# Shifted score pairs 0 and 1 and their exponentials placed between the two projections of a pipelined attention round

### Which function is being tuned?

```python
q = proj(query, Wq, bq); k = proj(key, Wk, bk); v = proj(value, Wv, bv)   # per head
scores = jnp.einsum('bhqd,bhkd->bhqk', q, k) / jnp.sqrt(hd)
# layer 0: where(mask, scores, -inf); layer 1: scores - decay * |i - j|; layer 2: neither
attn = softmax(scores, axis=-1)
ctx = jnp.einsum('bhqk,bhkd->bhqd', attn, v)
out = ctx @ Wo + bo
```

### What was edited?

On TensorE projection 1 is issued behind shifted pairs 0 and 1. On ScalarE exponentials 0 and 1 are issued between the two projections' reads, the high parts behind both reads and ahead of exponential 2, and the middle parts behind exponential 3. This applies to rounds that have both a batch to project and a batch to shift; the other rounds keep their order.

```diff
+                def exponential(pr):
+
+                    act.wait_ge(p_st, 8 * t.n + pr + 1)
+                    wait(act, p_pv, QUADS * t.n + pr // 2 - 1)
+                    nc.scalar.activation(PT[pr % 4].rearrange("p h a t -> p (h a t)"),
+                                         PTT[pr % 2][:, :, :].rearrange("p h k -> p (h k)"), ACT.Exp).then_inc(a_exp, 1)
...
                     for i, w in enumerate(projections(la)):
                         if i == 1:
+                            if lc is not None:
+                                exponential(0)
+                                exponential(1)
                             act.wait_ge(p_a, 4 * q.n + 3)
...
+                    high_parts()
                     if lc is None:
-                        high_parts()
                         middle_parts()
                 if lc is not None:
-                    for pr in range(NH // 2):
...
-                        if pr == 0 and la is not None:
-                            high_parts()
-                        if pr == 2 and la is not None:
+                    for pr in range(0 if la is None else 2, NH // 2):
+                        exponential(pr)
+                        if pr == 3 and la is not None:
                             middle_parts()
...
                 if la is not None:
                     wait(pe, v_bank, before)
                     project(q, la, 0)
-                    project(q, la, 1)
                 if lc is not None:
                     pe.wait_ge(s_nml[t.par], 16 * (t.m + 1))
                     shifted(t, lc, 0)
                     shifted(t, lc, 1)
+                if la is not None:
+                    project(q, la, 1)
+                if lc is not None:
                     for pr in range(NH // 2):
```

### What does the profiler show before the change?

The page is one execution under the profiler, slowest core; times in us unless marked ns, Lnnn a source line. Parts: engine busy times, 40 slices in busy tenths (PEclk is TensorE's granted clock), DMA queues, the critical chain, the costliest instruction groups (busy, mean ns, idle before and its releaser), DMA issues.

```text
span 1258.2 us, 18559 instructions
## 1 busy us (share of the span) xinstructions
PE 1091.7 (87%) x6616; PEld 734.5 (58%) x6616; DVE 595.6 (47%) x2176; ACT 415.3 (33%) x576; POOL 404.0 (32%) x352
## 2 busy tenths in 40 slices
PE   3699998837999999979999999889887289999995
PEld 3356565424666688846666666556553146666665
DVE  4677876563000000266777766878775701111111
ACT  2254444312222211324443445544543032222220
POOL 4353433005143444322211223323320141344433
PEclk9699999867999999979999999999988589999998
DMA  6734554422144333462343322345362032434421
GB/s 178 194 90 132 139 138 115 147 63 72 58 153 149 125 126 101 121 160 86 110 113 108 78 77 77 102 123 132 93 177 86 30 96 68 142 126 120 135 80 39
DMA packets 94640, 140.29 MB, mean 111 GB/s; under 512 B 17560, under 2 KB 74719, under 8 KB 94548
## 3 DMA queue, kind: packets, MB, share of 16 engines
q1 hardware_dynamic: 85332, 114.52, 31.8%
q0 software_dynamic: 9216, 24.58, 6.3%
HBM read 103.41 MB, written 35.66 MB: 111 GB/s over the span
## 4 chain that ended last, share of the span: by engine, by line
PE 70%; DVE 13%; issue 6%; ACT 4%; DMA 4%; POOL 1%; SPq 1%; POOLq 0%; DVEq 0%; ACTq 0%
PE PTT L1684 18%; PE PS L1699 8%; PE PO L1536 8%; PE PS L1477 6%; PE PTT L1521 5%; DVE JUNK L1175 4%; PE PS L1500 4%; PE PM L1699 4%; PE PO L1699 4%; PE PS L1485 3%; PE PM L1561 3%; ACT XINT L870 2%; PE PTT L1519 2%; PE PTT L1526 2%; DVE MX L1170 2%
## 5 line engine op out<-in xcount | busy, mean ns | idle before, releaser
L1684 PE MATMUL PTT<-YALL,WREG 128*128 128x512 f32 (+1 forms) x576 | 227.9, 555 | 3.7 <-issue 2.9
L870 ACT ACTIVATE XINT<-PTT 128x1024 f32<-128x1024 f32 x192 | 191.4, 1025 | 109.4 <-PE PTT L1521 74.7
L1500 PE MATMUL PS<-STK 96*128 96x256 bf16 x768 | 144.1, 290 | 47.2 <-DVE MX L1175 28.0
L1684 PEld LDWEIGHTS PTT<-YALL,WREG 128*128 128x128 f32 x576 | 111.1, 194 | 112.0 <-issue 108.2
L649 POOL TENSOR_TENSOR RSTD<-VE,POWH 128x2 f32<-128x2 f32 x48 | 34.4, 716 | 392.2 <-DVE VE L1010 391.9
L1521 PE MATMUL PTT<-STK 99*128 99x256 bf16 (+1 forms) x768 | 142.0, 284 | 20.6 <-ACT XINT L870 15.5
L1500 PEld LDWEIGHTS PS<-STK 96*128 96x128 bf16 x768 | 58.6, 101 | 128.7 <-DVE MX L1175 62.4
L1699 PE MATMUL PS<-WREG,STK 128*128 128x256 f32 x512 | 113.0, 379 | 0.0
L1521 PEld LDWEIGHTS PTT<-STK 99*128 99x128 bf16 (+1 forms) x768 | 74.6, 101 | 59.4 <-ACT XINT L870 26.0
L1175 DVE CUSTOM_DVE_ANT_0 JUNK<-PS,XINT 128x256 bf16<-128x256 f32 x256 | 94.2, 418 | 31.2 <-PE PS L1500 29.5
L1699 PEld LDWEIGHTS PS<-WREG,STK 128*128 128x128 f32 x512 | 97.4, 190 | 18.2 <-issue 5.7
(11 more groups left out here) (195 smaller groups left out, 1613.2 us busy)
## 6 DMA issues: line engine op xcount, KB each, us to landing
WREG<-in_w SPq DMA_DIRECT2D x32, 1024.0 KB, 6.2
query_key_parts<-QKP SPq DMA_DIRECT2D x24, 768.0 KB, 3.7
STK<-query_key_parts SPq DMA_DIRECT2D x96, 192.0 KB, 3.5
STK<-query_key_parts SPq DMA_DIRECT2D x96, 128.0 KB, 3.5
STK<-query_key_parts SPq DMA_DIRECT2D x96, 64.0 KB, 3.8
YALL<-in_ctxT SPq DMA_DIRECT2D x16, 256.0 KB, 3.1
WQKV<-in_wqkv SPq DMA_DIRECT2D x3, 768.0 KB, 5.1
Xall<-in_x SPq DMA_DIRECT2D x8, 256.0 KB, 6.7
```

What stands on the lines that cost most here:

```text
L870: nc.scalar.activation(PT[pr % 4].rearrange("p h a t -> p (h a t)"), PTT[pr % 2][:, :, :].rearrange("p h k -> p (h k)"), ACT.Exp).then_inc ...
L1500: ins = mm(bk[:, h * T:(h + 1) * T], QS[q.par][0:KSTK, 2 * hp + h, a * P:(a + 1) * P], KS[q.par][0:KSTK, 2 * hp + h, :], start=True, stop= ...
L1684: ins = mm(PTT[k % 4 // 2][:, k % 2, 0:cols.stop - cols.start], W1[par][:, c, f * P:(f + 1) * P], ZT[par][:, c, cols], start=(c == 0), sto ...
```

### What were the times without the change?

| what | value |
|---|---|
| median time | 1256.94 us |
| the profiled execution: its time, its span | 1260.48 us, 1258.2 us |
| PE (TensorE) busy | 1091.7 us, 87% |
| DVE (VectorE) busy | 595.6 us, 47% |
| ACT (ScalarE) busy | 415.3 us, 33% |
| POOL (GpSimd) busy | 404.0 us, 32% |
| mean granted TensorE clock | 0.936 of full speed |
| chain that ended last, by engine | PE 70%, DVE 13%, issue 6%, ACT 4%, DMA 4% |

### What was predicted before the run?

TensorE was taken to set the pace in attention rounds, so its idle time counts. Layer 2 gains 5.5 us, layer 0 gains 1.2, layer 1 pays 3.2: about 3.5 saved, 1253.5 us, 8 in 10 between 1246 and 1260.5.

### Did it help?

| what | before | after |
|---|---|---|
| median time | 1257.31 us (4 runs) | 1273.6 us (4 runs, 1272.34 to 1274.26) |
| the profiled execution: its time, its span | 1260.48 us, 1258.2 us | 1272.34 us, 1270.1 us |
| PE busy | 1091.7 us | 1088.2 us |
| mean granted TensorE clock | 0.936 | 0.936 |

A forecast was written before the change was run, and what follows sets the result against it.

The forecast's parts named there:

- Both waits should go, and no new ones come: Layer 2 rounds: TensorE's waits for exponentials at pairs 2 and 3 (0.75 and 0.71 us) vanish, with no new ones.
- The half clock behind the two waits: Layer 2: the granted clock, half for about 3 us behind these waits, recovers in some rounds; about 0.5 us back each.
- Layer 2 gains: Six layer 2 rounds: gain 1.46 us, pay 0.6, about 0.5 back from the clock; about 0.9 each, 5.5 us.
- Layer 1 only pays: Eight layer 1 rounds: longer shifted pairs already hide the exponentials, so they lose 0.4 us each, 3.2 us.
- About 0.5 us of new idle time falls in each changed round: TensorE's wait for the maxima's DMA: some 2.2 us, of which projection 0 alone covers 1.7; slightly more behind queued row stores.
- Layer 0 gains 1.2 us: Six layer 0 rounds: lose smaller waits, an estimated 0.8 us each, and pay 0.6; 1.2 us gained.
- Rounds without projections: Four rounds where TensorE waits some 2.2 us for the maxima's DMA, behind the output projection alone; no change in them was forecast.
- The way to the slower side: Maxima's DMA a microsecond later, VectorE's chain passing on delays: 20 rounds at 1.5 us less 9 gained, 1262 us or so.

### Why was the prediction wrong?

The prediction was 1253.5 us, faster; the time was 1273.6 us, slower by 1.33%, outside the range of 1246 to 1260.5.

The main cause: the small DMA of 24 KB that brings the negated row maxima to the shifted scores landed late, because two large stores were moved beside it. Projection 1 now stands behind the wait for this DMA and behind two shifted pairs, so the high parts, and with them parking, stack reads and row stores, come later, counted from TensorE's turn of the maxima: 2.5 to 3.4 us in layer 0, 0.7 to 3.4 in layer 2, 1.3 to 1.7 in layer 1. In part this lateness is the wait itself, handed on from round to round. In the two layers that store rows for the experts, two stores of 256 KB are then issued right ahead of the maxima's DMA, the DMA engines are nearly full (a share of 0.92 to 0.98 in four microseconds of one such round), and TensorE waits. With nothing changed but those two stores put behind that DMA, the changed kernel took 1255.41 us instead of 1273.6, a ratio of 0.997 to the kernel before, and its waits for the maxima were 21.4 us instead of 34.7. The same edit on the kernel before gave 1256.34 us, no difference (ratio 1.0).

Point by point:

- "Both waits should go, and no new ones come", said of the exponentials. Nearly right: the two waits at the third and fourth pair went, and TensorE waited 5.4 us for exponentials instead of 17.7. A small new wait came in five rounds of layer 2, where the first scores waited 0.27 us for ScalarE's read of projection 1, 1.4 us in all. The half clock behind the two waits was forecast to go in some rounds, and it did: four of layer 2's six projecting rounds had such a stretch before, one after.
- Layer 2 gains, estimated at 0.9 us a round, 5.5 us. The six rounds took 150.22 us instead of 154.72, 4.5 us less, but in part by luck: they paid 1.08 us a round in waits for the maxima, not 0.6, and gained more than the sum had. With the stores out of the way the same six rounds took 145.4 us.
- Layer 1 only pays, 0.4 us a round, 3.2 us. Right in kind: 1.95 us over eight rounds, with waits of 0.25 to 0.5 us in seven of them and 0.88 us in the first. No rows are stored there, so this is nearly the price of the lost cover alone.
- "About 0.5 us of new idle time falls in each changed round, a little more where row stores are queued ahead of it." This is the step that failed, the term of the sum that was mis-sized. In layer 0 the waits were 1.62 to 2.57 us (2.09 on average), in layer 2 0.42 to 1.75 us (1.08), and only layer 1 (0.45) kept to it. The landing time was taken from rounds of the kernel before, with their traffic; the change moves that traffic. The prediction saw that high and middle parts would fall elsewhere on ScalarE and asked only whether ScalarE would be late for TensorE, not what starts when they end: GpSimd's subtractions, parking, twelve stack reads and two stores, all ahead of the maxima.
- Layer 0 gains 1.2 us. Wrong: it paid 8.46 us. The gain was mis-sized too: the waits for exponentials were put at 0.8 us a round, and the trace of the kernel before has 0.37. With the stores moved, three of its rounds took 26.30 to 26.42 us, where the kernel before takes 26.33: what the exponentials give and what the cover costs cancel there. The six together still paid 2.5 us, nearly all in the two rounds that have no stores ahead.
- Rounds without projections, taken as unchanged, paid too: the first such round behind layer 0's and behind layer 2's projections waited 3.44 and 4.08 us for the maxima instead of 2.41 and 2.27, and 2.44 and 2.81 with the stores moved.
- The way to the slower side that the prediction named was a DMA that lands a microsecond later, with stores and context loads in the queue. That was the right mechanism, but its sum was wrong: 20 rounds at 1.5 us less 9 us gained are 21 us lost, some 1278 us, where the prediction wrote 1262. Measured were 1273.6 us and 1.14 us of wait a round in the 20 rounds. The range, which ended at 1260.5, left out even the lower figure.
- With the stores moved, 3.7 us were saved (1255.41 beside 1259.11 us for the kernel before in the same session) where 3.5 were predicted. That is luck in its parts: layer 0 lost 2.5 us and layer 1 1.8, and layer 2 gained 9.3.

What is left open. Three rounds have no stores ahead and waited 1.62, 2.03 and 1.27 us, and moving the stores changed that little (1.39, 2.15 and 1.03). In the last two of them the stack reads are issued until 0.1 to 0.2 us ahead of the turn, but in another round with the stores moved reads that ended 0.33 us behind the turn left the DMA at 3.0 us from issue to landing, so the reads alone don't explain it. With nothing changed in the kernel before but the high and middle parts 2 to 4 us later on ScalarE, waits came with both projections as cover: 0.47 to 0.78 us in the four rounds of layer 0 with stores ahead, 1.60 us in one without, and none in layer 1. So lateness is enough to make waits, in either order of TensorE. That the maxima's DMA is itself issued later, behind the stores, adds little: 2.3 of the 22.7 us that the 20 changed rounds waited for it. Given a queue of its own, so that it was never issued late, the kernel took 1274.38 us and waited 38.1 us for it, so its place in the queue isn't the cause; how the DMA engines share their time between the transfers is open.

### What carries over to other kernels?

When work on one engine is delayed, follow it to the DMAs that it releases, and write down beside which small, urgent DMA they will then stand. A latency read from rounds of the old order holds only for the old traffic; a stage with less traffic (here layer 1) shows the bare price, and the difference between stages shows what the moved traffic adds. Large stores that nobody waits for belong behind a small transfer that somebody does; in the kernel before, where that transfer had time to spare, the same move gave nothing (ratio 1.0). And add up the way to the other side as carefully as the forecast.

### What did the runs show of the hardware?

A DMA of 24 KB on a queue of its own was no faster than behind 512 KB on the shared one: 4.1 and 4.2 us from issue to landing in two rounds of layer 0, with the DMA engines at a share of 0.88 to 1.07 and 0.92 to 0.98, against 3.0 us where the stores came behind it, and 2.7 to 2.9 us in layer 1's rounds.

A wait can cost more than itself. With the maxima's DMA on a queue of its own, TensorE waited 2.97 us in one round of layer 0, and the work behind it ran slower: groups of two shifted-score matmuls, 0.38 us elsewhere, took 0.59 to 0.64. The kernel after shows the same behind a wait of 1.75 us in layer 2 that ended at 840.92, in its windows of TensorE (length, busy us, granted clock, DMA share, GB/s):

```profile
840.00:842.00 2.00, 1.08 (x9) 1.00 0.03 8
842.00:844.00 2.00, 2.00 (x6) 0.54 0.00 0
844.00:846.00 2.00, 2.00 (x9) 0.61 0.00 0
```

The granted clock was near its lower level of 1.2 GHz for most of 4 us, and that round took 27.22 us where its neighbours took 25.2 to 25.3. The length of the wait doesn't decide it: a wait of 2.73 us in the run with the own queue and one of 2.57 us in the kernel after, both in layer 0, left the clock at 1.00. The mean granted clock of the whole kernel is 0.936 before and after. Of layer 2's six projecting rounds, four had a stretch at the lower level behind two waits for exponentials in the kernel before (0.50 from 862 to 864 us) and one has it after; but around the first wait for the maxima behind each phase's last projection such stretches grew, from about 4 us to about 7 and 10.
